# Later feed-forwards and the joined stage of a two-layer network, reordered on one core

**Trace summary.** The page is one execution under the profiler, slowest core; times in us unless marked ns, Lnnn a source line. Parts: engine busy times, 40 slices in busy tenths (PEclk is TensorE's granted clock), DMA queues, the critical chain, the costliest instruction groups (busy, mean ns, idle before and its releaser), DMA issues. The chain is left out here.

```text
span 1217.2 us, 20633 instructions
## 1 busy us (share of the span) xinstructions
PE 1070.9 (88%) x8632; PEld 736.4 (60%) x8642; DVE 526.6 (43%) x1199; ACT 459.2 (38%) x658; POOL 271.5 (22%) x406
## 2 busy tenths in 40 slices
PE   5999866988899988999899699999998985899997
PEld 3555633444355655566574465667567655799996
DVE  4566689665247777741421323665122104000000
ACT  3756544555345444451213115554220122121121
POOL 3023201100013334331202000555310100322221
PEclk9999987999999999999999799999998986899999
DMA  8400000000060000000000020000511201855510
GB/s 249 63 1 2 2 1 1 0 1 0 1 138 2 2 3 2 2 1 1 1 1 0 1 73 15 2 2 29 180 35 37 84 18 66 337 189 189 187 68 5
DMA packets 55341, 60.54 MB, mean 50 GB/s; under 512 B 23587, under 2 KB 47055, under 8 KB 55250
## 3 DMA queue, kind: packets, MB, share of 16 engines
q1 hardware_dynamic: 52306, 52.93, 14.0%
q0 software_dynamic: 2944, 6.30, 1.6%
HBM read 54.76 MB, written 7.21 MB: 51 GB/s over the span
## 5 line engine op out<-in xcount | busy, mean ns | idle before, releaser
L632 DVE TENSOR_REDUCE small<-ps 128x16 f32<-128x1920 f32 (+1 forms) x64 | 142.2, 2221 | 62.4 <-PE ps L1213 41.0
L942 ACT ACTIVATE r_a<-ps 120x1024 f32<-120x1024 f32 (+1 forms) x128 | 124.1, 1021 | 23.7 <-PE ps L1248 23.4
L1522 PE MATMUL ps<-r_a,r_w 128*128 128x512 f32 x256 | 116.7, 615 | 1.5 <-ACT r_a L1017 1.5
L1315 PE MATMUL ps<-r_w,r_k 128*128 128x256 f32 x512 | 112.3, 380 | 5.1 <-ACT r_k L1091 5.1
L1315 PEld LDWEIGHTS ps<-r_w,r_k 128*128 128x128 f32 x512 | 96.8, 190 | 23.7 <-issue 9.3
L1266 PE MATMUL ps<-r_a,onesf 128*32 128x256 f32 (+1 forms) x768 | 90.6, 385 | 8.2 <-ACT r_a L942 8.1
L1522 PEld LDWEIGHTS ps<-r_a,r_w 128*128 128x128 f32 x256 | 50.3, 199 | 62.7 <-issue 60.9
L1725 PEld LDWEIGHTS ps<-feat_block,w_block 128*128 128x128 f32 x736 | 86.8, 194 | 1.5 <-ACT feat_block L1819 0.4
L1725 PE MATMUL ps<-feat_block,w_block 128*128 128x128 f32 x736 | 87.0, 277 | 0.0
L1737 PE MATMUL ps<-w_all,hidden_block 128*128 x368 | 83.1, 379 | 0.0
L1017 ACT ACTIVATE r_a<-ps,pvec 128x512 f32<-128x512 f32 x40 | 28.4, 772 | 142.8 <-PE ps L1155 142.8
(11 more groups left out here) (228 smaller groups left out, 1802.4 us busy)
## 6 DMA issues: line engine op xcount, KB each, us to landing
w_block<-in_L_ffn_W SPq DMA_DIRECT2D x23, 1024.0 KB
w_all<-in_L_ffn_W SPq DMA_DIRECT2D x8, 1024.0 KB, 9.1
r_w<-in_L_xattn_a_li_w SPq DMA_DIRECT2D x4, 1024.0 KB, 7.3
x_all<-in_x SPq DMA_DIRECT2D x4, 512.0 KB, 7.0
x_rows<-x_all SPq DMA_DIRECT2D x4, 512.0 KB, 3.0
x_rows<-r_a SPq DMA_DIRECT2D x4, 512.0 KB, 3.0
y_all<-in_L_ffn_w_gate SPq DMA_DIRECT2D x1, 1024.0 KB, 10.9
y_all<-in_L_ffn_w_up SPq DMA_DIRECT2D x1, 1024.0 KB, 13.3
```

What stands on the lines that cost most here:

```text
L632: step(dve.tensor_reduce(nm.rearrange("p (j s) -> p j s", j=4), src, AX.X, ALU.max, negate=True))
L942: act.activation(PT[0:nk, 2 * x:2 * x + 2, :], bank(n % 2, 2 * x, 2)[0:nk], ACT.Exp, scale=scale).then_inc(sem["exp_done"], 1)
L1315: ins_ = pe.matmul(o[:, t // 2, (t % 2) * D:(t % 2 + 1) * D], src[:, c, t * P:(t + 1) * P], w[:, c, :], start=(c == 0), stop=(c == chunks ...
L1522: ins_ = pe.matmul(o, LI[a]["li2"][:, c, m * P:(m + 1) * P], FT3[:, c, :], start=(c == 0), stop=(c == KC - 1))
```

**Starting point.**

- time, median of 3 runs: 1219.19 us (1217.59 to 1222.14)
- profiled execution, own time: 1219.2 us
- its span: 1217.2 us
- TensorE matmul busy: 1070.9 us (88%)
- VectorE busy: 526.6 us (43%)
- ScalarE busy: 459.2 us (38%)
- GpSimd busy: 271.5 us (22%)

**Task.**

```
x = x + cross_attention_16_heads(layernorm(x), ctx)        # x 8 x 256 x 256, ctx 8 x 120 x 128
x = x + ternary_gated_ffn(layernorm(x))                    # quantized weights and rows, inner 1024
x = x + two_attention_blocks(layernorm(x), ctx)            # a1 (self, causal), then a2 (context)
x = x + expert_ffn(layernorm(x))                           # 8 experts, the best one of each token
...
# a block: x_out = x + attended @ li1 + b;  x_out + gelu(ln3(x_out) @ li2 + b) @ li3 + b   (inner 1024)
# expert_ffn: logits = xf @ Wg + bg; one_hot(argmax(logits)) selects gelu(xf @ W1[e]) @ W2[e]
```

**Patch.** In the first later feed-forward the inner units go ahead of the transposes of the pair finished before, and each down projection goes ahead of the queries. In the second, the inner units go ahead of the transposes as well, the gate of the pair before goes between the halves of the down projection, and VectorE picks the experts of that pair before it takes up the next result. The first projection after attention a2 is cut in two around the first transposes. The last pair's result is added, normalised, transposed and gated in two halves, one of them between the last quarters of the down projection. In the joined stage the transposes and the gained copies (`a1_input`) for the projections come earlier, the copies and the rounding (`whole`) change places on ScalarE, and the last pair's transposes use other banks, ahead of the last two projections of the pair before.

```diff
+        LAST_HEAD = 3
...
+        def a1_rows(p):
+            return ps[:, 0:2, :] if p == NP - 1 else ps[:, 6:8, :]
...
+        def last_rows(h):
+
+            return ps[:, 2 - 2 * h:4 - 2 * h, 0:S]
...
-                    if i >= 1:
+                    if 1 <= i < NP:
                         rstd()
+                for h in range(2):
+
+                    rstd(2)
...
+                    if p + 1 < NP:
+                        dve.wait_ge(sem["logits_done"], p + 1)
+                        biased(bank(0, 2), 0, PT_TILES).then_inc(sem["lg_ready"], 1)
+                    else:
+                        for h in range(2):
+                            dve.wait_ge(sem["lg_half"], h + 1)
+                            ins_ = biased(bank(1, h), 2 * h, 2)
+                        ins_.then_inc(sem["lg_ready"], 1)
...
-                for i in range(NP + 2):
-                    if 1 <= i < NP:
-                        normed_sum(i, NP)
-                    if 1 <= i <= NP:
-                        p = i - 1
+                for i in range(1, NP):
+                    normed_sum(i, NP)
+                    if i >= 2:
+                        choose(i - 2)
+                    p = i - 1
...
+                choose(NP - 2)
+
+                p = NP - 1
+                dve.wait_ge(sem["yb_ready"], NP + p + 1)
+                for h in range(2):
+                    if h == 0:
+                        dve.wait_ge(sem["dn_half"], 1)
+                    else:
                         dve.wait_ge(sem["dn_done"], NP + p + 1)
+                    rows = X[p][:, 2 * h:2 * h + 2, :]
+                    ins_ = dve.tensor_tensor(rows.rearrange("p t n -> p (t n)"), bank(1, 2 + h), rows.rearrange("p t n -> p (t n)"), ALU.add)
+                    if h == 1:
                         ins_.then_inc(sem["x5_ready"], 1)
                         dve.wait_ge(sem["x5_ready"], p + 1)
-                        k = stats(X[p])
-                        if p >= 1:
-                            dve.wait_ge(sem["xqT_done"], NP + p)
-                            dve.wait_ge(sem["x5h_stored"], 16 * p)
-                        apply(XHQ, X[p], k).then_inc(sem["xhq_ready"], 1)
-                    if i >= 2:
-                        choose(i - 2)
+                    else:
+                        step(ins_)
+                    k = stats(rows, P, 2)
+                    if h == 0:
+                        dve.wait_ge(sem["xqT_done"], NP + p)
+                        dve.wait_ge(sem["x5h_stored"], 16 * p)
+                    ins_ = apply(XHQ[:, 2 * h:2 * h + 2, :], rows, k, P, 2)
+                    ins_.then_inc(sem["xh_half"], 1)
+                choose(NP - 1)
...
-                def a1_inputs(p):
+                def a1_input(p, e):
                     act.wait_ge(sem["c_xT_done"], p + 1)
                     if p >= 1:
 
-                        act.wait_ge(sem["c_done"], 12 * p)
-                    for name, dst, e in (("c_ftx_ready", FTX, "lnx"), ("c_fty_ready", FTY, "lny")):
-                        gained_copy(dst, ps[:, 6:8, :], f"L1_xattn_a1_{e}_g", f"L1_xattn_a1_{e}_b").then_inc(sem[name], 1)
+                        act.wait_ge(sem["c_done"], 12 * (p - 1) + (4 if e == "x" else 12))
+                    gained_copy(FTX if e == "x" else FTY, a1_rows(p), f"L1_xattn_a1_ln{e}_g", f"L1_xattn_a1_ln{e}_b"
+                                ).then_inc(sem[f"c_ft{e}_ready"], 1)
+
+                def a1_inputs(p):
...
                     project_copies(p - 2, HEAD + 2, HEAD + 3)
+                    project_copies(p - 2, HEAD + 3, 12)
                     whole_copy(p, 1)
-                    project_copies(p - 2, HEAD + 3, 12)
-                    whole(p, 2)
                     if p >= 1:
                         a1_inputs(p - 1)
+                    whole(p, 2)
+                    silu(p, 3)
+                    project_copies(p - 1, 0, 1)
                     whole_copy(p, 2)
-                    silu(p, 3)
-                    project_copies(p - 1, 0, 2)
+                    project_copies(p - 1, 1, 2)
                     if p + 1 < NP:
                         input_copy(p + 1)
                     project_copies(p - 1, 2, 3)
                     if p + 1 < NP:
                         silu(p + 1, 0)
-                    project_copies(p - 1, 3, 4)
                     whole(p, 3)
+                    if p + 1 < NP:
+                        project_copies(p - 1, 3, 4)
                     whole_copy(p, 3)
-                    project_copies(p - 1, 4, HEAD)
-                project_copies(NP - 2, HEAD, 12)
-                a1_inputs(NP - 1)
+                    if p + 1 < NP:
+                        project_copies(p - 1, 4, HEAD)
+                project_copies(NP - 2, LAST_HEAD, 10)
...
                     values_copies(p)
+                table(ACT.Gelu)
                 for i in range(1, NP + 2):
                     if i <= NP:
                         ff_inputs(i - 1, 0, "a1")
+                        hidden("a1")
                     if i >= 2:
                         act.wait_ge(sem["xqT_done"], i - 1)
                         gained_copy(FTQ, ps[:, 2:4, :], "L1_xattn_a2_lnx_g", "L1_xattn_a2_lnx_b").then_inc(sem["ftq_ready"], 1)
-                    if i <= NP:
...
 
 
-                for i in range(1, NP + 2):
-                    if i <= NP:
-                        ff_inputs(i - 1, NP, "a2")
+                for i in range(1, NP + 1):
+                    ff_inputs(i - 1, NP, "a2")
+                    hidden("a2")
                     if i >= 2:
                         act.wait_ge(sem["xqT_done"], NP + i - 1)
                         act.activation(FTQ, ps[:, 2:4, :], ACT.Copy).then_inc(sem["ftq_ready"], 1)
-                    if i <= NP:
-                        hidden("a2")
+                for h in range(2):
+                    act.wait_ge(sem["xT_half"], h + 1)
+                    if h == 0:
+
+                        act.wait_ge(sem["logits_done"], NP - 1)
+                    act.activation(FTQ[:, :, S * h:S * (h + 1)], last_rows(h), ACT.Copy).then_inc(sem["fq_half"], 1)
 
             @block.tensor
             def _(pe):
...
                 def a1_transposes(p):
                     pe.wait_ge(sem["c_xh_ready"], p + 1)
-                    if p >= 1:
+                    if p == NP - 1:
+                        pe.wait_ge(sem["hh_done"], 2 * TILES)
+                    elif p >= 1:
                         pe.wait_ge(sem["c_ready"], 12 * p)
-                    transpose_rows(ps[:, 6:8, :], XHC).then_inc(sem["c_xT_done"], 1)
+                    transpose_rows(a1_rows(p), XHC).then_inc(sem["c_xT_done"], 1)
...
                             n, m = 12 * p + k, k % 4
                             o = ps[:, 6 + n % 2, :]
-                            if k < 2:
-
+                            if k == 0:
                                 pe.wait_ge(sem["c_ftx_ready"], p + 1)
+                            if k == (4 if p == NP - 1 else 0):
+
                                 pe.wait_ge(sem["c_fty_ready"], p + 1)
-                            else:
+                            if n >= 2:
...
                     project(p - 2, HEAD + 1, HEAD + 2)
                     down(p, 0)
                     gate_up(p, 2)
-                    project(p - 2, HEAD + 2, HEAD + 3)
+                    project(p - 2, HEAD + 2, 12)
                     hidden_transposes(p, 1)
-                    project(p - 2, HEAD + 3, 12)
+                    if p >= 1:
+
+                        a1_transposes(p - 1)
                     down(p, 1)
-                    if p >= 1:
-                        a1_transposes(p - 1)
                     gate_up(p, 3)
+                    project(p - 1, 0, 1)
                     hidden_transposes(p, 2)
-                    project(p - 1, 0, 1)
+                    project(p - 1, 1, 2)
                     down(p, 2)
-                    project(p - 1, 1, 2)
                     if p + 1 < NP:
                         input_transposes(p + 1)
                     project(p - 1, 2, 3)
                     if p + 1 < NP:
                         gate_up(p + 1, 0)
-                    project(p - 1, 3, 4)
+                    if p + 1 < NP:
+                        project(p - 1, 3, 4)
                     hidden_transposes(p, 3)
-                    project(p - 1, 4, HEAD)
+                    if p + 1 < NP:
+                        project(p - 1, 4, HEAD)
                 down(NP - 1, 3)
-                project(NP - 2, HEAD, 12)
+                project(NP - 2, LAST_HEAD, 10)
                 a1_transposes(NP - 1)
+                project(NP - 2, 10, 12)
                 project(NP - 1, 0, 8)
 
-                pe.wait_ge(sem["hh_done"], 2 * TILES)
+                pe.wait_ge(sem["c_ftx_ready"], NP)
                 scores(FIRST["a1"])
...
                 for i in range(1, NP + 2):
                     if i <= NP:
                         ff_transposes(i - 1, "a1")
-                    if i < NP:
```

(177 more changed lines are left out.)

8 lines of the change are left out of this document (2 added, 6 removed).

**Predicted.** The prediction took TensorE as the limit where the change acts, losing time to waits and a lower clock behind most of them. Terms of 22, 18 and 9 us made 49 off 1219.2: 1171 us, range 1160 to 1185.

**After the run.** The changed kernel takes 1157.06 us in the median (1154.88 to 1160.95) against 1218.39 us for the kernel before in the same comparison (1217.56 to 1222.14).

A forecast was written before the change was run, and what follows sets the result against it.

The forecast's parts named there:

- The third: In the joined stage: earlier transposes and copies hide about half the projections' waits for ScalarE's gained inputs, 9 us.
- the second term: In the second later feed-forward: gate waits, slow clock behind them and smaller waits go, net 18 us.
- First later feed-forward: There, three waits for normalisation (17.8 us) and 6 us of lost clock vanish, about 2 us newly exposed; net 22 us.
- Second later feed-forward: There, two gate waits (9 us), 4 us of slow clock, another 4 us and 1.5 us from the split tail go; net 18.
- Joined stage: There, earlier transposes and copies hide about half of 9.4 us of waits plus as much in smaller ones, some clock: 9 us.
- The way to the other side: Not faster if VectorE's chains reappear before the next pair's transposes and gained inputs cost the joined stage 9 us: 1228 us.

**Why the prediction was wrong in size.**

The kernel became 61 us faster (1218.4 to 1157.1 us, ratio 0.9486) because TensorE, the engine that limits it in these stages, no longer stands before late inputs: work that was ready was put ahead of work that had to wait. In the profiles before and after, TensorE's idle time fell by 43.5 us, and its matmuls took 14.5 us less while the granted clock rose from 0.956 to 0.973 of full speed. The direction, the mechanism and two of three terms of the forecast held. The third was mis-sized, and the forecast of 1171 us, range 1160 to 1185, came out 14 us too slow. Put back one at a time, the parts of the change cost 61 us, where the forecast had 49: of the 12 us between, 8.5 lie in the joined stage, 1.8 in a table load that was not forecast and 1.7 in the two feed-forwards. (The forecast's own sums are loose by less than 1 us: the second term's parts add up to 18.5 us, not 18, and 49 off 1219.2 is 1170.)

*First later feed-forward: forecast 22 us, right.* The forecast was that inner units (the matmuls by li2) placed ahead of the finished pair's transposes cover three waits for VectorE's normalisation (3.62, 3.65 and 10.57 us), give back about 6 us of slow clock behind them, and expose about 2 us of ScalarE's input copies. With only this feed-forward put back the kernel took 1179.7 us, 22.7 more, the waits were 3.63, 3.66 and 10.57 us again, the matmuls of the stage took 5.9 us longer, and the changed kernel shows the exposed copies at 1.54 us.

*Second later feed-forward: forecast 18 us, right.* Choosing the experts on VectorE before its long chain of normalisation, with the gate between the halves of the down projection, was to remove two waits of 4.5 us with their clock, and some small ones. With it put back on all engines the kernel took 1176.0 us, 19.0 more, with two waits of 4.47 us again. The split tail was given 1.5 us; from the start of the last down projection to the routing the trace went from 28.96 to 27.36 us, 1.6 less. It was not tried apart.

*Joined stage: forecast 9 us, wrong.* This is the step that failed. The waits there were put at twice the 9.4 us for ScalarE's gained inputs, and half was to go "with some clock": half of the waits is already 9.4, so nothing was added for the slow clock, although the other two terms had it. (The smaller waits were also put low: from the second pair's second tile on, they sum to 13.5 us.) With this stage put back alone the kernel took 1174.5 us, 17.5 more. From that tile on, idle time fell by 10.3 us between the traces of before and after, close to the forecast, and the busy time of the matmuls by another 5.0 us. Between the kernel with this stage put back and the changed kernel, whose traces hold the same number of matmuls there, it is 10.1 us of idle time and 6.5 us of busy time. So what the forecast had at nothing, the slow matmuls behind the waits, is 5.0 to 6.5 us. Three projections of four matmuls took 3.5 to 3.6 us behind waits of 2.14 us and take 1.9 to 2.0 now, and 32 matmuls took 15.37 us behind a wait of 2.97 and take 13.90. The first two rows are of the kernel before, the others of the changed kernel.

```profile
208.30 3.62 PE L1446 MATMUL ps<-r_a,r_w 128*128 128x512 f32 x4 [2.14 <-ACT r_a L1017]
321.49 15.37 PE L1446 MATMUL ps<-r_a,r_w 128*128 128x512 f32 x32 [2.97 <-ACT r_a L1017]
...
207.50 1.88 PE L1507 MATMUL ps<-r_a,r_w 128*128 128x512 f32 x4
309.13 13.90 PE L1507 MATMUL ps<-r_a,r_w 128*128 128x512 f32 x32
```

Within the stage, the earlier transposes and copies are worth 9.6 us by time and 7.7 in the trace (they alone put back), and the rounding ahead of the copy 3.6 us in the trace (put back alone), two waits of 1.73 us. By the traces the stage gained 16.4 us between the means of several executions. About 5 of them are left to the last pair's new place; that was not tried apart.

*The table load: not forecast.* The load of the gelu table moved behind the copies of the context. Put back, it lengthened TensorE's wait for them from 0.59 to 2.10 us; the stretch took 1.5 us more in the trace, and the time (1158.8 us) can't tell that from nothing. The page "ScalarE: Activation LUTs" of the Trainium skill, section "What ACT_TABLE_LOAD costs", gives about 1283 ns for such a load, and the trace agrees with 1.28 us. It adds a drain of about 1380 ns to each switch; here 0.02 us passed between the instruction before and the load and 0.01 us between the load and the next one, and that drain does not show.

*The way to the other side: did not occur.* VectorE's chains were to reappear in front of the next pair's transposes. In the feed-forwards the next pairs' transposes wait for none of them. What is left there is a wait of 0.57 us ahead of the first transposes after attention a2, and 1.53 and 2.88 us for the last pair's two halves, where the kernel before waited 4.56 us for the last pair's gate. In the joined stage one new wait of 6.70 us for VectorE's rows stands ahead of the earlier transposes, in place of waits of 3.81 and 1.04 us: 1.9 us given back, well below the gain.

On the clock: in the kernel before, in the 3.75 us behind the wait of 10.57 us, the granted clock was 0.50, which is the lower of the two levels, 1.2 GHz; in the changed kernel it was 1.00, 2.4 GHz, through the 95 us from 565 to 660. The views are of the kernel before, and then of the kernel after.

```profile
690.35:694.10 3.75, 3.75 (x11) 2.72 (x12) 0.00 (x0) 1.45 (x2) 0.00 (x0) 0.50 0.00 0
```

```profile
565.00:660.00 95.00, 93.46 (x343) 61.59 (x342) 37.28 (x113) 24.78 (x37) 20.26 (x23) 1.00 0.00 1
```

The page "TensorE: Matmul & The Clock Gate" of the Trainium skill, section "What's actually happening", names these two levels. The traces agree as far as they show the clock, as a half and the whole of full speed.

**What to carry to other kernels.**

Where engines run in program order, look for a wait of the limiting engine and put ready work of the next item ahead of it; the work here was the same, and 61 us of 1218 went. Price such a wait with what runs slower behind it, in every stage: here 43.5 us of idle time took 14.5 us of slow matmuls with it. In the joined stage that share was 5.0 to 6.5 us. The forecast left it out there, and with its range moved down by as much it would have held the 1157 us. One pair of profiles is not enough for a stage that varies: measured by one pair the joined stage gained 12.6 us, by time and over more executions 16 to 18.

**What was not expected of the hardware.**

A short wait has no fixed price. With only the early transposes and copies of the joined stage put back, four projection matmuls took 3.48 us behind a wait of 2.14 us and 1.96 us behind one of 2.09 us in one and the same trace. The wait ahead does not tell them apart: in the kernel before, waits of 0.64 and then 2.14 us were followed by 3.51 us at the place where waits of 0.64 and 2.09 us were followed by the 1.96. Behind a wait of 2.10 us the eight matmuls of the context's keys took 2.92 us in the kernel before and 1.79 us with only the table load put back. Why is open. The first row is of the kernel before, the second of the kernel with the early transposes and copies put back.

```profile
249.50 3.51 PE L1446 MATMUL ps<-r_a,r_w 128*128 128x512 f32 x4 [2.14 <-ACT r_a L1017]
...
247.72 1.96 PE L1506 MATMUL ps<-r_a,r_w 128*128 128x512 f32 x4 [2.09 <-issue]
```

The next view, of the kernel with the early transposes and copies put back, gives busy times and granted clock behind the first two waits named above: 0.55 and 1.00.

```profile
208.10:211.50 3.40, 3.33 (x5) 1.18 (x6) 3.33 (x8) 2.00 (x3) 0.00 (x0) 0.55 0.03 5
247.70:249.60 1.90, 1.88 (x5) 0.85 (x6) 1.87 (x6) 1.90 (x3) 0.00 (x0) 1.00 0.05 9
```

The joined stage's first round (the first pair's pass through it), with its many short waits, took 38.8 to 42.2 us in eight executions, and the slow groups in it were not the same ones each time.
